# The one-hot edge-owner matrix: a 16-bit difference and one unsigned comparison in place of two comparisons and a subtraction

**Profiler page.** The page is one execution under the profiler, slowest core; times in us unless marked ns, Lnnn a source line. Parts: engine busy times, 40 slices in busy tenths (PEclk is TensorE's granted clock), DMA queues, the critical chain, the costliest instruction groups (busy, mean ns, idle before and its releaser), DMA issues.

```text
span 824.1 us, 20894 instructions
## 1 busy us (share of the span) xinstructions
PE 779.2 (95%) x5638; PEld 671.0 (81%) x5638; DVE 695.1 (84%) x2929; ACT 673.2 (82%) x1377; POOL 292.3 (35%) x579
## 2 busy tenths in 40 slices
PE   3789999999999999999999999999999999999972
PEld 2578888888888888888888888888888888888762
DVE  3788888998888899888889988888998888888662
ACT  2677888888888888888888888888888888888853
POOL 3533344423334442333444233344423334431110
PEclk9999999999999999999999999999999999999995
DMA  3111111121111101111210111121021111101100
GB/s 105 48 50 39 52 60 50 34 59 60 46 50 60 56 28 59 60 43 55 59 53 31 60 60 39 57 59 55 28 60 59 49 48 53 47 25 46 53 7 13
DMA packets 46881, 40.67 MB, mean 49 GB/s; under 512 B 4784, under 2 KB 38192, under 8 KB 46768
## 3 DMA queue, kind: packets, MB, share of 16 engines
q1 hardware_dynamic: 46768, 39.35, 16.0%
HBM read 34.81 MB, written 4.52 MB: 48 GB/s over the span
## 4 chain that ended last, share of the span: by engine, by line
PE 90%; DVE 4%; ACT 2%; issue 2%; DMA 1%; POOL 0%; SPq 0%; DVEq 0%; ACTq 0%; POOLq 0%
PE psT L319 44%; PE psY L319 19%; PE psM L319 14%; PE psX L319 11%; PE psM L412 1%; PE psM L401 1%; PE psX L388 1%; DVE Q L545 1%; DVE Wsc L519 1%; DVE msg L527 1%; DMA cst<-in_packed 1%; ACT KG L768 0%; DMA eb<-edge_values 0%; ACT ex L715 0%; ACT zexp L741 0%
## 5 line engine op out<-in xcount | busy, mean ns | idle before, releaser
L319 PE MATMUL psT<-parts,Q 128*128 128x384 f32 (+1 forms) x1280 | 268.4, 332 | 10.2 <-DVE Wsc L519 5.4
L519 DVE SCALAR_TENSOR_TENSOR Wsc<-KG,cst,psT 128x128 f32<-128x128 f32 x640 | 195.1, 341 | 49.7 <-ACT KG L768 49.4
L319 PEld LDWEIGHTS psT<-wT,hid 128*128 128x128 f32 x1280 | 168.6, 190 | 56.9 <-issue 56.1
L319 PEld LDWEIGHTS psT<-parts,Q 128*128 128x128 f32 x1280 | 192.5, 191 | 24.3 <-issue 15.2
L319 PE MATMUL psT<-wT,hid 128*128 128x128 f32 x1280 | 208.0, 285 | 1.0 <-DVE msg L527 0.4
L319 PE MATMUL psY<-Wsc,msg 128*128 128x128 f32 x1280 | 196.7, 276 | 0.0
L768 ACT ACTIVATE KG<-psT 128x512 f32<-128x512 f32 x320 | 188.9, 591 | 8.2 <-PE psT L319 7.6
L527 DVE SCALAR_TENSOR_TENSOR msg<-psT,eT,KG 128x128 f32<-128x128 f32 x640 | 193.4, 343 | 1.5 <-PE psT L319 1.3
L319 PEld LDWEIGHTS psY<-Wsc,msg 128*128 128x128 f32 x1280 | 170.9, 192 | 1.6
L864 POOL TENSOR_SCALAR tt<-mv 128x2 f32<-128x2 f32 x64 | 17.6, 275 | 379.0 <-DVE mv L509 376.7
L545 DVE SCALAR_TENSOR_TENSOR Q<-iota,oo,Qend 128x640 fp32r<-128x640 f16 x128 | 124.0, 969 | 0.0
(11 more groups left out here) (89 smaller groups left out, 1134.7 us busy)
## 6 DMA issues: line engine op xcount, KB each, us to landing
eb<-edge_values SPq DMA_DIRECT2D x128, 160.0 KB, 3.1
xin<-in_x SPq DMA_DIRECT2D x32, 128.0 KB, 3.0
adjin<-in_adj SPq DMA_DIRECT2D x32, 128.0 KB, 3.0
xpost<-in_x SPq DMA_DIRECT2D x32, 128.0 KB, 2.9
out<-res SPq DMA_DIRECT2D x32, 128.0 KB, 2.8
edge_values<-erow SPq DMA_DIRECT2D x64, 5.0 KB
cst<-in_packed SPq DMA_DIRECT2D x1, 582.5 KB, 4.4
iota<-in_slots SPq DMA_DIRECT2D x1, 320.0 KB, 5.0
```

The lines of the kernel that those rows point to most:

```text
L319: return nc.tensor.matmul(o, a, b, start=start, stop=stop)
L519: v.scalar_tensor_tensor(Wsc[b.p4][:, t * P:(t + 1) * P], KG[b.p4][:, t, 0, :], tcol[:, t:t + 1], psT[:, bank(b, t), 1, :], ALU.is_equal, ...
```

**Starting point.**

- median of three runs: 826.38 us (826.01 to 828.27)
- profiled execution, own time: 825.95 us
- its span in the trace: 824.1 us
- TensorE matmul busy: 779.2 us (95%)
- TensorE weight loads busy: 671.0 us (81%)
- VectorE busy: 695.1 us (84%)
- ScalarE busy: 673.2 us (82%)
- GpSimd busy: 292.3 us (35%)
- chain of waits that ended last: TensorE 90%, VectorE 4%, ScalarE 2%
- mean granted clock of TensorE: 0.986

**Reference program.**

```python
h = relu(layernorm(x))
# L0: filter network on the edge value e = adj[b, i, j], 64 Gaussians
g  = exp(coeff * (e[..., None] - offsets)**2)
Wf = ssp(g @ W1.T + b1) @ W2.T + b2
y[b, i] = sum_j rf[b, j] * Wf[b, i, j] * adj[b, i, j]**2      # rf = h @ Wa.T
x = x + ssp(y @ Wd1.T + bd1) @ Wd2.T + bd2
# L1: twice  h = swish((adj @ h) @ W + b),  h = relu(layernorm(x)) at first
x = x + h
```

**Modification.** Before, a column s (numbered from 1) belonged to node p where s > begin and not s > end: one comparison over 1280 columns in slot 3 (Qend), then a comparison and a subtraction in one instruction with two tensor operands, over one half of the columns in slot 5 and the other in slot 7. After, columns are numbered from 0; slot 3 writes s - begin as a 16-bit signed integer (Qdist), and slot 5 reads the same bits as unsigned, adds `begin` back and compares with `end`. Where s - begin is negative the unsigned reading is above 64,000, so the sum is above any `end`. Slot 5 covers all 1280 columns in one instruction, and nothing is left in slot 7. TensorE waits once for a batch's Q, at the head of its step.

```diff
-        Qend = sb("Qend", [P, T], F16)
+        Qdist = sb("Qdist", [P, T], I16)
...
             def operands(b, t):
 
-                if t in (0, 4):
-                    pe.wait_ge(S["Q_d"], 2 * b.n + (2 if t else 1))
                 if t == 0:
+                    pe.wait_ge(S["Q_d"], b.n + 1)
                     pe.wait_ge(S["key_d"], 2 * b.pair + 2)
...
-            def column_bounds(m, t):
-
+            def owners(m, t):
+
+                begin, end = (oo[:, k, m.pair, m.p2:m.p2 + 1] for k in range(2))
                 if t == 3:
                     if m.n == 0:
                         dve.wait_ge(S["iota_in"], 16)
                     dve.wait_ge(S["oo_d"], m.pair + 1)
-                    wait(dve, S["Q_d"], 2 * m.n)
-                    v.tensor_scalar(Qend[:, :], iota[:, :], oo[:, 1, m.pair, m.p2:m.p2 + 1], None, ALU.is_gt)\
-                     .then_inc(S["Qe_d"], 1)
-                if t in (5, 7):
-                    h = (t - 5) // 2
-                    part = slice(h * HALF, (h + 1) * HALF)
-                    dve.wait_ge(S["Qe_d"], m.n + 1)
-                    wait(dve, S["kx_d"], TILES * (m.n - 2) + (h + 1) * TILES // 2)
-                    v.scalar_tensor_tensor(Q[m.p2][:, part], iota[:, part], oo[:, 0, m.pair, m.p2:m.p2 + 1],
-                                           Qend[:, part], ALU.is_gt, ALU.subtract).then_inc(S["Q_d"], 1)
+                    wait(dve, S["Q_d"], m.n)
+                    v.tensor_scalar(Qdist[:, :], iota[:, :], begin, None, ALU.subtract).then_inc(S["Qm_d"], 1)
+                if t == 5:
+
+                    dve.wait_ge(S["Qm_d"], m.n + 1)
+                    wait(dve, S["kx_d"], TILES * (m.n - 1))
+                    v.tensor_scalar(Q[m.p2][:, :], Qdist[:, :].bitcast(U16), begin, end, ALU.add, ALU.is_lt)\
+                     .then_inc(S["Q_d"], 1)
...
-        "slots": np.arange(1, T + 1, dtype=np.float16)[None, :],
+        "slots": np.arange(T, dtype=np.float16)[None, :],
```

More of the change, by code:

```diff
@@ L20 @@
 I32 = mybir.dt.int32
+I16 = mybir.dt.int16
+U16 = mybir.dt.uint16
 AX = mybir.AxisListType
@@ L196, in build @@
             adjTp adjT_d ahi adjS_d maskN_d rank_d rank_c deg_d offs_d oo_d key_d
-            Qe_d Q_d kx_d w_d et_d erow_d dsq_d gau_d x_d ex_d hid_d gw_d gc_d msg_d y_mm
+            Qm_d Q_d kx_d w_d et_d erow_d dsq_d gau_d x_d ex_d hid_d gw_d gc_d msg_d y_mm
             yT_d dp ds_d abs_d dexp_d dln_d dsp_d ep xb_d x2_d bn2_d mv2_d rs2_d nm2_d h2_d
@@ L695, in step @@
                     if (b + 1).within(NB):
-                        column_bounds(b + 1, t)
+                        owners(b + 1, t)
             steps(dve, step)
```

**After the run.** Change in run time: -1.7%.

| | before | after |
|---|---|---|
| median | 826.19 us (825.04 to 828.27, 4 runs) | 811.56 us (811.00 to 813.64, 4 runs) |
| ratio | | 0.9827, 95% interval 0.9811 to 0.9843 |
| span of the profiled execution | 824.1 us | 808.8 us |
| VectorE busy | 695.1 us | 655.4 us |
| TensorE matmul busy | 779.2 us | 768.6 us |

The account below looks back on a forecast made before the run. TensorE, busy 167.47 of 168 us, was taken to set the pace. Fill terms of +0.6 us and up to 1.2 us back, with a few tenths from TensorE's idle time, summed to about -0.8 us: 825.6 us, range 823.0 to 828.6.

Parts of the forecast that it names:

- The step that failed: Steady part: TensorE sets the pace, so saved VectorE work returns at most 0.5 to 0.6 us per 168, about 2.3 us.
- The fill: Start of the run, batch 0: +0.6 us for all of Q, up to 1.2 us back from a later half.
- A later half of Q on the chain of waits: Fill, at 43 us: a half of 1.23 us leaves the chain, giving back up to 1.2 us.
- the first, whole Q: Fill, batch 0: all of Q must precede TensorE's first products, where one half did before; +0.6 us.
- The 16-bit difference: VectorE, slot 3: same shape and widths as the old comparison, so 561 ns was kept.
- The last comparison: VectorE, slot 5, all 1280 columns: between 561 ns and 1938 ns, estimated at 1.4 us.
- VectorE lost 39.7 us of busy time in place of 34: Whole run: about 0.5 us less VectorE work per batch, 34 us in all, nearly all becoming idle time behind TensorE.
- The way to the other side named in the forecast: Slots 3 (+0.84 us) and 5 (+0.45 us): late list and message products cost 8 us, 834 us; slower by over 0.3%: 0.11.

**Why the prediction was wrong.**

The prediction foresaw no change to speak of (825.6 us, with a range of 823.0 to 828.6), since TensorE, busy for 99.7% of the steady time, was taken to leave VectorE's saved time no use. Measured were 811.56 us. (A step handles one batch and has ten slots, 0 to 9; the "messages" are VectorE's products msg.)

- **The main cause of the gain.** TensorE's products of slot 2 wait for messages that VectorE makes in slot 9 of the step before, and the half of Q that stood in slot 7 (0.87 us) made those messages late. In the kernel before, TensorE loaded the weights of slot 2 0.11 us after the messages' end, and lost about 0.23 us in even and 0.33 us in odd steps to that wait. After the change nothing of Q stands in slot 7, these waits are gone, and a pair of steps is 23.50 us in place of 23.99. Shown twice over: the old instructions, only moved from slots 5 and 7 to slots 3 and 5, took 811.29 us, as good as the change, with VectorE's busy time unchanged (694.9 us against 695.1); and 0.34 us of work that nobody waits for, put into slot 7 (of the new arithmetic in halves), cost 11.1 us, while the same work in slot 3 cost 0.25 us, no more than the runs of one kernel differ. All these kernels keep TensorE's two waits for Q, so it was not the dropping of one of them that gained. A piece in slot 7 is not late by itself: new halves of 0.61 us in slots 5 and 7 left no wait at slot 2.
- **The step that failed: TensorE's busy time was read as TensorE at its limit.** From 167.47 us busy of 168 it was reckoned that at most 0.5 to 0.6 us in 168 could come back. Yet a stretch of 168 us went from 1235 matmuls to 1262 at the same clock. A matmul's end is modelled in the profile, and the recorded ends cover the wait: ahead of slot 2 of an even step the last products are recorded from 413.32 to 413.93 us and the next start at 413.92 us, though the weight loads paused for 0.15 us between them. The wait did show elsewhere: in the idle time of the weight loads (0.26 us and 0.15 us ahead of slot 2, put down to "issue"), and in slots of the same eight products that took 1.26 us at one place and 1.03 us at another. Not every such pause is a wait to be won: ahead of the products psX of slots 4 and 6 and the filter products behind them the weight loads pause for 0.19 to 0.55 us in the kernel before and in the kernel after alike. The Trainium skill, "Perfetto Trace Analysis", section "Identifying the Most-Contended Engine", holds that matmul busy time is not a good measure of how close TensorE is to its limit, as matmuls are pipelined, and goes by the share of the peak matmul rate and by the busy share of the weight loads instead. The trace agrees: matmul busy time of the stretch went from 167.47 to 168.00 us, that of the weight loads from 145.00 to 147.35 us.
- **The fill, from which nearly the whole forecast gain was drawn, gave none.** A later half of Q on the chain of waits was to give up to 1.2 us and the first, whole Q to cost 0.6 us. The whole Q cost 0.06 us on the chain (0.87 us against 0.81), and TensorE began 0.27 us earlier, but the slot-2 products at 45.5 us came 0.34 us later; the later piece of Q did leave the chain, and TensorE's own slower products took its place there, at a granted clock of 0.52 of 2.4 GHz from 36 to 40 us and 0.63 from 40 to 44 us, where the kernel before had 1.00. With the old halves moved to slots 3 and 5 the clock stayed at 1.00 and the same products came at 43.87 us, so the lower clock is the likely cause; it was not tested by itself.
- **The sizes.** The 16-bit difference cost 550 ns, against a forecast of 561. The last comparison took 1090 ns against an estimate of 1.4 us, so VectorE lost 39.7 us of busy time in place of 34. That by itself decides nothing: the moved old instructions gained as much without any of it.
- **The way to the other side named in the forecast** was late list and message products through more work in slots 3 and 5. Slot 3 did not grow, but slot 5 did act so, to a smaller degree: with the same new arithmetic in halves in slots 5 and 7 the kernel took 805.11 us, 6 us less than the change, which has it all in slot 5. Where slot 5 held both old halves (2.11 us in even steps), VectorE's copy behind them, which frees a bank for TensorE's products of slot 8, came late and TensorE waited 0.63 us for it, and slot 0 waited for late messages of slot 7: 846.32 us.
- **What stays open.** No record names the message count as what released slot 2; it follows from the code, the constant 0.11 us and the effect of the work added in slot 7. Of the 6 us that one piece of Q costs against two halves, the lengths of the stretches give about two thirds to slot 0 (0.17 us for a pair of steps) and the rest to slot 8 (0.08 us); no run separates them.

**What to carry to other kernels.**

A matmul engine that shows 99% busy may still be waiting once a step: compare the same group of products at its different places in the step, and look for pauses of the weight loads that begin right after another engine's result, before calling the engine full. Work on a helper engine is priced by what stands behind it in program order and who waits for that: here 0.34 us in every step cost next to nothing ahead of a pause, and 11 us in all ahead of a product that the matmul engine waits for. When one long instruction replaces two, ask which later result the first place now delays; here two halves in two slots were 6 us better than one piece.

**What the runs showed of the hardware.**

- A comparison with one 16-bit tensor operand and 32-bit output takes 606 ns for 640 columns and 944 ns for 1280 (medians), 0.53 ns per further column; the two-operand form took 877 ns for 640. The Trainium skill, "VectorE: DVE Perf Modes", section "Mode 2×_2P — use both read ports for one tensor", has single-source operations in SBUF at two results per cycle. At the 0.96 GHz that the same page of the Trainium skill gives in its section "Specifications", that is an estimate of 0.52 ns per column, and the trace agrees with 0.53.
- In slot 5 of even steps Q ran beside GpSimd's split of `parts` (0.40 and 0.74 us) and took longer: 1.31 us in place of 0.88 (old half), mostly 1.32 in place of 0.94 (new whole), 0.99 in place of 0.61 (new half). With the halves in slots 3 and 5 the old instructions kept to 0.88 us (mean 884 ns), GpSimd's second piece beside the one in slot 5 took 1.27 us in place of 0.73, and GpSimd's busy time rose from 63.04 to 70.54 us in 168 us. That they hold each other up is the likely reading; it was not tested by itself.
- In the fill the granted clock of TensorE differed between the kernels. Busy time of 36 to 40 us, after:

```profile
36.00:40.00 4.00, 3.72 (x11) 2.31 (x12) 1.53 (x10) 1.45 (x4) 1.63 (x4) 0.52 0.23 64
```

  In the kernel before it was 1.00 there. A mean of 0.52 is nearly all at the lower level of 1.2 GHz, after a stretch in which TensorE was idle for 2.60 of 6 us (30 to 36 us; before, 2.38 us, and no fall); the group of four psX products at 37.65 us took 1.65 us, where one at the full clock takes 0.92 us. What set the fall off stays open.
